# Scan stage: decayed state plus drive as one VectorE operation of 1024 elements instead of two of 512

## The diff under test

The two additions of a step become one of 1024 elements over both PSUM banks of U. The counter `v_ok` goes up by 3 a step instead of 4, and whoever waited for a half of h now waits for all of it: the two multiplications of the next step and ScalarE's squares of the norm. The merged addition waits for both halves of U and both halves of a.

```diff
--- before.py
+++ after.py
@@ -837,7 +837,7 @@
         yT = sb("yT", [P, 2, P])
         so = sb("so", [P, 2, D])
 
-        U = ps("U", [P, 2, 2, WH])
+        U = ps("U", [P, 2, W])
         dA = ps("dA", [P, W])
         Y = ps("Y", [P, WH])
         N = ps("N", [P, WH])
@@ -849,7 +849,7 @@
         z_ok = cnt("z_ok", 1)
         th_ok = cnt("th_ok", 1)
         dA_ok = cnt("dA_ok", 2)
-        v_ok = cnt("v_ok", 4)
+        v_ok = cnt("v_ok", 3)
         u_ok = cnt("u_ok", 2)
         y_ok = cnt("y_ok", 1)
         yg_ok = cnt("yg_ok", 1)
@@ -952,10 +952,10 @@
                 if q == 0:
                     pe.wait_ge(t_ld[s], 16 * NT * (j // RING + 1))
                 if t >= 2:
-                    pe.wait_ge(v_ok.sem, v_ok.at(t - 2, 4))
+                    pe.wait_ge(v_ok.sem, v_ok.at(t - 2, 3))
                 for n in (0, 2, 1, 3):
                     r = slice(n // 2 * B, n // 2 * B + B)
-                    mm = pe.matmul(U[:, t % 2, n // 2, n % 2 * DI:(n % 2 + 1) * DI],
+                    mm = pe.matmul(U[:, t % 2, n * DI:(n + 1) * DI],
                                    bd[r, s, q, n % 2 * P:(n % 2 + 1) * P], dtx[r, s, q], start=True, stop=True)
                     if n % 2:
                         mm.then_inc(u_ok.sem, 1)
@@ -994,7 +994,7 @@
 
             def contract(j):
                 s = j % RING
-                pe.wait_ge(v_ok.sem, v_ok.at(4 * j + 3, 4))
+                pe.wait_ge(v_ok.sem, v_ok.at(4 * j + 3, 3))
                 if norms_until(4 * j + 3):
                     pe.wait_ge(c_ok.sem, c_ok.at(norms_until(4 * j + 3) - 1))
                 for n in range(4):
@@ -1056,8 +1056,8 @@
 
             def norm(t):
                 i = t // STEPS
+                act.wait_ge(v_ok.sem, v_ok.at(t, 3))
                 for half in range(2):
-                    act.wait_ge(v_ok.sem, v_ok.at(t, 3 + half))
                     act.activation(sq[:, half], h[:, t % HR, half * WH:(half + 1) * WH], ACT.Square,
                                    accum_out=ssq[:, i % 2, half:half + 1]).then_inc(sq_ok.sem, 1)
 
@@ -1101,23 +1101,21 @@
                 at = slice(half * WH, (half + 1) * WH)
                 v.wait_ge(dA_ok.sem, dA_ok.at(t, half + 1))
                 if t:
-                    v.wait_ge(v_ok.sem, v_ok.at(t - 1, 3 + half))
+                    v.wait_ge(v_ok.sem, v_ok.at(t - 1, 3))
                 v.tensor_tensor(a[:, at], h[:, (t - 1) % HR, at], dA[:, at], ALU.mult).then_inc(v_ok.sem, 1)
 
-            def driven(t, half):
-                at = slice(half * WH, (half + 1) * WH)
-                v.wait_ge(u_ok.sem, u_ok.at(t, half + 1))
-                v.wait_ge(v_ok.sem, v_ok.at(t, 1 + half))
-                if t >= HR and half == 0:
+            def driven(t):
+                v.wait_ge(u_ok.sem, u_ok.at(t, 2))
+                v.wait_ge(v_ok.sem, v_ok.at(t, 2))
+                if t >= HR:
                     v.wait_ge(y_ok.sem, y_ok.at(t // 4 - 2))
                 if t % STEPS == 1:
-                    if half == 0:
-                        bounded(t - 1)
-                        v.wait_ge(fac_ok.sem, fac_ok.at(t // STEPS))
-                    v.scalar_tensor_tensor(h[:, t % HR, at], a[:, at], fac[:, 0:1], U[:, t % 2, half], ALU.mult,
+                    bounded(t - 1)
+                    v.wait_ge(fac_ok.sem, fac_ok.at(t // STEPS))
+                    v.scalar_tensor_tensor(h[:, t % HR], a[:], fac[:, 0:1], U[:, t % 2], ALU.mult,
                                            ALU.add).then_inc(v_ok.sem, 1)
                 else:
-                    v.tensor_tensor(h[:, t % HR, at], a[:, at], U[:, t % 2, half], ALU.add).then_inc(v_ok.sem, 1)
+                    v.tensor_tensor(h[:, t % HR], a[:], U[:, t % 2], ALU.add).then_inc(v_ok.sem, 1)
 
             def bounded(t):
                 v.wait_ge(n_ps.sem, n_ps.at(norm_at(t)))
@@ -1134,8 +1132,7 @@
                 decayed(t, 1)
                 if t % 4 == 1 and t > 4:
                     gated(t // 4 - 1)
-                driven(t, 0)
-                driven(t, 1)
+                driven(t)
             gated(NTILE - 1)
 
 
```

## What the kernel has to compute

```python
a    = exp(dt[t] * A) * h          # "decayed": dA times the state before
h    = a + drive[t]                # "driven": drive = B[t] (x) dt[t]*x[t], in PSUM as U
if t % 10 == 0:                    # the bound on the state's norm, every 10th step
    fac = max(mean-square norm of h, 1) ** -0.5    # applied to a at step t+1 and to C at step t
y[t] = C[t] . h                    # "contract", for four steps at once
```

## The kernel as it stood

| what | value |
|---|---|
| median of 3 runs | 2201.38 us (2190.58 to 2217.7) |
| the profiled execution's own time | 2202.66 us |
| its span in the trace | 2200.9 us |
| mean granted TensorE clock | 0.842 of full |
| DVE busy | 1411.3 us (64%) |
| PE busy | 1750.0 us (80%) |
| ScalarE busy | 1093.5 us (50%) |
| GpSimd busy | 774.2 us (35%) |
| the scan's first and last a = h * dA | 1000.7 us and 1798.9 us from the start |

### Profiler output for the unedited kernel

The page is one execution under the profiler, slowest core; times in us unless marked ns, Lnnn a source line. Parts: engine busy times, 40 slices in busy tenths (PEclk is TensorE's granted clock), DMA queues, the critical chain, the costliest instruction groups (busy, mean ns, idle before and its releaser), DMA issues. The chain is left out here.

```text
span 2200.9 us, 33024 instructions
## 1 busy us (share of the span) xinstructions
PE 1750.0 (80%) x10712; PEld 1018.4 (46%) x10712; DVE 1411.3 (64%) x2905; ACT 1093.5 (50%) x1773; POOL 774.2 (35%) x500
## 2 busy tenths in 40 slices
PE   4778888787787878777888889888888866777766
PEld 2334434434433444434555555555555444666653
DVE  3544554545545454436888777978778865788776
ACT  2222333322322232227778777878777854455543
POOL 1000000000000000007787768767776754333310
PEclk9898999889889898996789676968777877899888
DMA  4122222222222222217555444545445523111002
GB/s 155 67 85 74 91 72 91 87 81 87 91 91 80 82 81 81 78 64 152 138 133 150 120 125 117 149 120 150 120 128 141 135 75 97 57 57 51 26 2 77
DMA packets 257319, 212.28 MB, mean 96 GB/s; under 512 B 21440, under 2 KB 243648, under 8 KB 257184
## 3 DMA queue, kind: packets, MB, share of 16 engines
q1 hardware_dynamic: 257184, 210.69, 32.9%
HBM read 126.72 MB, written 83.89 MB: 96 GB/s over the span
## 5 line engine op out<-in xcount | busy, mean ns | idle before, releaser
L933 POOL TENSOR_TENSOR s_z<-s_a,s_dtb 128x1024 f32<-128x1024 f32 x256 | 595.5, 2363 | 9.2 <-DMA s_dtb<-dt 9.2
L958 PE MATMUL s_U<-s_dtx,s_bd 32*128 32x256 f32 x2048 | 355.7, 474 | 118.9 <-DVE s_h L1120 51.3
L1105 DVE TENSOR_TENSOR s_a<-s_h,s_dA 128x512 f32<-128x512 f32 x512 | 326.8, 678 | 33.4 <-ACT s_dA L1045 33.4
L1045 ACT ACTIVATE s_dA<-s_z 128x512 f32<-128x512 f32 x512 | 287.4, 594 | 90.0 <-DVE s_a L1105 83.5
L623 DVE TENSOR_TENSOR m_hid<-m_hb,m_pc 128x512 f32<-128x512 f32 x128 | 88.0, 687 | 380.7 <-PE m_pc L332 313.1
L958 PEld LDWEIGHTS s_U<-s_dtx,s_bd 32*128 32x128 f32 x2048 | 213.6, 222 | 242.7 <-issue 85.7
L1120 DVE TENSOR_TENSOR s_h<-s_a,s_U 128x512 f32<-128x512 f32 x460 | 293.4, 678 | 1.9 <-PE s_U L958 1.9
L304 POOL TENSOR_SCALAR m_pt<-m_mv 128x4 f32<-128x4 f32 x16 | 3.7, 230 | 779.6 <-DVE m_mv L635 779.6
L1037 ACT ACTIVATE s_z<-s_z 128x1024 f32<-128x1024 f32 x256 | 267.1, 1043 | 5.9 <-POOL s_z L933 5.9
L323 PE MATMUL m_gu<-m_xnT,m_gate_w 128*128 128x512 f32 x288 | 177.6, 702 | 86.1 <-DVE m_bcd L658 51.8
L510 ACT ACTIVATE m_sl<-m_gu 128x512 f32<-128x512 f32 x144 | 85.5, 594 | 229.2 <-PE m_gu L324 229.0
(11 more groups left out here) (187 smaller groups left out, 2596.4 us busy)
## 6 DMA issues: line engine op xcount, KB each, us to landing
bcd<-m_bcd SPq DMA_DIRECT2D x32, 1024.0 KB, 4.0
s_dtb<-dt SPq DMA_DIRECT2D x256, 128.0 KB, 2.9
s_dtx<-dtx SPq DMA_DIRECT2D x128, 128.0 KB, 3.0
s_bd<-bcd SPq DMA_DIRECT2D x128, 128.0 KB, 3.1
s_cd<-bcd SPq DMA_DIRECT2D x256, 64.0 KB, 2.8
xc<-m_xc SPq DMA_DIRECT2D x16, 512.0 KB, 2.7
G<-m_G SPq DMA_DIRECT2D x16, 512.0 KB, 2.9
dt<-m_dt SPq DMA_DIRECT2D x16, 512.0 KB, 2.9
```

The lines of the kernel that those rows point to most:

```text
L933: pool.tensor_tensor(z[:, t % ZR].rearrange("p (n d) -> p n d", n=4), a16[:], dtb[:, j % RING, t % 4].unsqueeze(1).broadcast_to([P, 4, DI] ...
L958: mm = pe.matmul(U[:, t % 2, n // 2, n % 2 * DI:(n % 2 + 1) * DI], bd[r, s, q, n % 2 * P:(n % 2 + 1) * P], dtx[r, s, q], start=True, stop= ...
L1045: act.activation(dA[:, at], z[:, t % ZR, at], ACT.Exp, scale=16.0).then_inc(dA_ok.sem, 1)
L1105: v.tensor_tensor(a[:, at], h[:, (t - 1) % HR, at], dA[:, at], ALU.mult).then_inc(v_ok.sem, 1)
```

## On the chip

Run time went up by 3.2%.

The changed kernel took 2273.44 us (median of 4 runs, 2259.19 to 2288.51) against 2209.54 us before (4 runs, 2190.58 to 2225.53): 1.032 times the time before, with a 95% interval of 1.0198 to 1.0441, so the kernel became slower beyond the noise, and the interval's lower end lies just under 2%. The profiled execution took 2259.19 us, its span is 2257.4 us against 2200.9 us, and its mean granted TensorE clock 0.83 against 0.842. From the first to the last multiplication the scan stage went from 798.2 us (1000.7 to 1798.9) to 855.7 us (999.4 to 1855.1): all of the 56.5 us between the two spans lies there. Both profiled executions are among the faster ones of their kernel, so they are 56.5 us apart where the medians are 64 us apart.

What follows compares the result with a forecast made beforehand. VectorE was taken to set the pace of a plain scan step, 2.39 us. Later starts of 39 us, less 10 absorbed by waits, plus 5 for the norm gave 34 us more: 2235 us, 1.5% slower, range 2214 to 2256.

Steps and rivals of the forecast that it cites:

- the sum: Over the scan: 39 us of later starts, less 10 us absorbed by waits, plus 5 us for the norm, 34 us.
- The direction and the mechanism: In the scan: addition waits for a's second half, next multiplication for the whole addition; a plain step 0.18 us more.
- The size of the gap: On VectorE: about 36 ns idle before an operation that waits for the one just before it, twice a plain step.
- The term of 39 us: VectorE's later starts over the scan, unabsorbed: 192 x 0.18 + 64 x 0.07 = 39 us.
- The row behind a reduction to 32 elements: Profile row, 1024 elements with PSUM source: 1224 ns, 1.0 us idle over 28, about 36 ns each.
- What the waits absorb: VectorE's 30 gate waits and 20 decay waits absorb the extra of a step ahead, some 10 us over the scan.
- The norm: Every tenth step: squares start up to 0.6 us later, partly hidden behind PE's drive; 0.2 us x 26 = 5 us.
- The case of 55 us: Strongest way to over 2% slower: nothing absorbed, each norm pays 0.6 us, 39 + 16 = 55 us, 2256 us; chance 0.26.

## Afterwards

### Why the prediction was wrong

The prediction was 2235 us with a range to 2256, 34 us or 1.5% slower; measured were 2273.44 us, 64 us or 3.2% slower. (It started from 2201.38 us; with one more run the kernel before has 2209.54 us, which is 8 of the 38 us between 2235 and 2273.) Main cause of the loss: after the change each VectorE operation, or pair of halves, waits for the one directly before it, and then starts 0.09 to 0.11 us after its end instead of 0.08 us ahead of it, so a plain step takes 2.70 us instead of 2.39. Over the scan the later starts add 58 us, where the sum had 39 us; that is the step that failed first. The second is the clock of PE, which the sum left as it was: fewer steps of the scan ran while PE was granted 2.4 GHz, 137 of 256 against 156.

How the loss divides between the two is known only roughly. In the profiled executions a step that starts at 2.4 GHz takes 2.80 us before and 3.07 us after, one at 1.2 GHz 3.61 and 3.65 us. By these numbers 42 to 46 of the 57.5 us are the gaps' at a fixed split of the steps, and 11 to 15 us are the 19 steps' that changed level (an estimate). Between the medians the gaps' share is smaller: of the 64 us some 36 us remain between single executions at the same mean clock, and 31 us where three extra matmuls in every four steps raised the clock of both kernels (2191.27 and 2221.93 us; in their profiled executions only 18 us of the difference lie in the scan).

**The direction and the mechanism: right.** It said that the merged addition waits for the second half of a and the next multiplication for the whole addition, and that this outweighs the issue saved. With two halves kept and the two waits put in, the kernel took 2289.22 us, 1.032 times the time before: a loss of the same size without the merged operation. With the merged operation and no dependence on the operation directly before (another recurrence, the same operations), it took 2173.39 us, 0.979 times.

**The size of the gap: wrong.** It took 36 ns for a start right behind the operation waited for, from an operation of 1024 elements behind a reduction. Behind these multiplications and additions the gap is 0.09 and 0.11 us, and the pair of multiplications takes 1.29 us where 1.275 was taken, so a plain step grew by 0.31 us instead of 0.18. The term of 39 us measured 58 us: the timeline has 174 starts 0.18 us later, 211 starts 0.12 us later and 25 starts 0.06 us later. The row behind a reduction to 32 elements gives too short a gap for an operation behind one that writes 512 or 1024; whether the kind of producer or its size makes the difference was not separated. The merged operation itself was sized well, 1220 ns against the 1224 ns taken. The Trainium skill, page VectorE: DVE Perf Modes, section The DRAIN you can't avoid, says of a chain of eight copies that a semaphore after each costs nothing extra. This case's trace doesn't agree for its operations: without a wait on the operation directly before, the next starts 0.08 us ahead of its end, with one 0.09 to 0.11 us behind it, 0.17 to 0.19 us apart.

**What the waits absorb: right in sum, wrong in its parts.** It took some 10 us over the scan. VectorE's waits other than the norm's fell by 8.0 us in sum. But that is the balance of two larger things: at 1.2 GHz the waits fell from 1.15 to 0.89 us a step and so took up nearly the whole of the gaps, and 19 more steps ran at 1.2 GHz, where a step waits longest. In the pair with extra matmuls, where the clock did not fall (0.83 and 0.85 in the scan), all the waits together gave back 41 us (147.3 to 106.4 us).

**The clock: the step that is missing.** The sum treated PE's speed as given. The granted clock of the scan fell from 0.77 to 0.75 here, and time goes with it: at a mean clock of 0.831 and 0.832 the kernel before took 2222 and 2225 us, at 0.830 the changed one took 2259 us, some 36 us more, and at 0.813 it took 2288.5 us. That the order of VectorE's work moves this clock is shown by edits of nothing but VectorE's waits: halves with both waits brought 0.70 in the scan, and halves where only the addition waits, half the gaps, 0.65 and 2308.64 us, 4.2% more. With three quarters of PE's contraction left out, PE got 0.52 to 0.53, and the kernel before and the changed one took 2260.5 and 2255.66 us: there VectorE's waits fell from 214.1 to 161.6 us, and the gaps are free. The Trainium skill, page TensorE: Matmul & The Clock Gate, section Part 1, says that the throttled state is the default and that activity releases it. The runs agree: extra matmuls raised the clock of the scan from 0.77 to 0.83 and made the kernel before 1.0% faster (2191.27 us, 0.990 times), fewer lowered it.

**The norm: small, as said.** 5 us were taken; its wait grew by 6.7 us (38.4 to 45.1). With only the squares made later it grew by 1.2 us, so most of the growth came another way.

Right by accident: the absorbed part, 10 us taken and 8.0 us measured, since the loss of clock hid what the waits gave back. The case of 55 us in which nothing is absorbed and each norm pays 0.6 us lies near the 57.5 us of the scan, but by other terms: the norm paid 0.26 us each time, and the gaps were larger than it had them. Not settled: why a single gap gives a lower clock than two, and how much exactly of the loss is the clock's. The kernels with extra matmuls differ from the others in more than the clock, and a run of the changed kernel with the clock held by other means wasn't tried.

### What to carry to other kernels

Two halves that alternate are a software pipeline within one engine: before merging them, count for each operation whether the one it waits for is the one directly before, and price the gap from a row with the same kind and size of producer (0.04 us behind a small reduction was 0.09 to 0.11 us here). Where PE swings between its two clocks, a change on another engine can move the clock: read the granted clock of the stage in both kernels before explaining a difference, and price the change once for each level (here 0.27 us a step at 2.4 GHz and 0.04 us at 1.2 GHz). An unchanged sum of waits doesn't mean that nothing was absorbed: sort the waits by the clock. Less work for PE is not faster by itself: here doing only a quarter of the contraction made the kernel 2.4% slower, and three matmuls in four steps whose result nobody uses made it 1.0% faster.

### What the runs showed of the hardware

- A VectorE operation of 512 or 1024 f32 that waits for the one directly before starts 0.09 us behind a multiplication's end and 0.11 us behind an addition's; with no such wait it starts 0.08 us ahead of the end; an operation of 1024 f32 behind a reduction to 32 elements has a gap of 0.04 us.
- One operation of 1024 f32 with a source over two PSUM banks takes 1220 ns and, undisturbed, holds the next start back by 1.13 us, against 1.20 us for two of 512.
- The mean clock granted in the scan was 0.52 with a quarter of the contraction, 0.77 with all of it, 0.83 with three extra matmuls in four steps, 0.65 with one gap a step added on VectorE and 0.70 with two, both with halves and PE's work unchanged.
- In this scan the level decides what a gap costs: with the change a step took 0.27 us more at 2.4 GHz and 0.04 us more at 1.2 GHz.
